# Sixteen batch slots in a memory-attention stage, with the mask as a product

## The edit

The stage is written out as 16 slots of one batch, followed by slots in which the last normalisations and stores drain. The mask of all batches is loaded once as 16 rows, turned into 0 or -1e30, and enters the scores as a first product of a selection matrix `pick` and `neg`. VectorE takes the maximum straight from the score bank, and exp reads that bank too, with the maximum as its bias. The context of batch n+1 is turned in slot n, by pieces of 128 rows (all four feature chunks of a piece in one bank), before the scores of batch n. The low parts of the context rows are made by GpSimd. Loads of x, layer norm and stores are by batch. Three context buffers and eight x buffers stand in place of two and of the group's. The exhibit leaves out the removed lines and the lists of semaphores; `since(engine, signal, n)` waits for event n of a signal.

```diff
@@ -2899,217 +2899,286 @@
 
     def memory():
 
...
+        ph, ctx = "me", ExitStack()
+        NT = B + 4
         scale = 1.0 / float(np.sqrt(D))
...
+        XR, CR = 8, 3
+        cin = [sb(f"{ph}_ctx{n}", [P, 3, D], F32, ctx) for n in range(CR)]
         ch, cl = ([sb(f"{ph}_c{s}{n}", [P, KC, S2E], F32R, ctx) for n in range(2)] for s in "hl")
         rh, rl = ([sb(f"{ph}_r{s}{n}", [P, 3, D], F32R, ctx) for n in range(2)] for s in "hl")
...
+        x = [sb(f"{ph}_x{n}", [S, D], F32, ctx) for n in range(XR)]
+        xh, xl = ([sb(f"{ph}_x{s}{n}", [P, KC, S], F32R, ctx) for n in range(2)] for s in "hl")
+        mask = sb(f"{ph}_mask", [B, S2], U8, ctx)
+        mf = sb(f"{ph}_mf", [B, S2], F32, ctx)
+        neg = sb(f"{ph}_neg", [B, S2E], F32R, ctx)
...
+        pick = sb(f"{ph}_pick", [B, B, S], F32R, ctx)
...
+        valid = sb(f"{ph}_valid", [S, B], F32, ctx)
         E = [sb(f"{ph}_e{n}", [S, S2], F32, ctx) for n in range(2)]
...
+        mx, nm, sm, rs, rv = ([sb(f"{ph}_{c}{n}", [S, 1], F32, ctx) for n in range(2)] for c in ("mx", "nm", "sm", "rs", "rv"))
         eh, el = (sb(f"{ph}_e{s}", [P, 3 * S], F32R, ctx) for s in "hl")
...
+        ctx_bank, score_bank, turn_bank, out_bank, x_bank = bank[0:3], bank[3], bank[4], bank[5:7], bank[7]
...
+        rows_of = lambda a, b_: a.rearrange("(b t) d -> b t d", t=S)[b_, :, :]
 
         def do_sp():
...
+            ctxv = t["ctx_2048"]
+            def load_ctx(b_):
+                c, s_ = cin[b_ % CR], ctx_in[b_ % CR].sem
+                sp.dma_start(c[:, 0:2, :], ctxv[b_, 0:2 * P, :].rearrange("(n p) d -> p n d", p=P)).then_inc(s_, 16)
+                sp.dma_start(c[0:KEYS[2], 2, :], ctxv[b_, 2 * P:S2, :]).then_inc(s_, 16)
+            def load_x(b_):
+                sp.dma_start(x[b_ % XR][:], rows_of(xs[4], b_)).then_inc(x_in[b_ % XR].sem, 16)
+            load_ctx(0)
+            load_x(0)
+            sp.dma_start(mask[:], t["mask_BxS2_bk0"]).then_inc(mask_in.sem, 16)
+            load_x(1)
+            load_ctx(1)
+            load_ctx(2)
+            for b_ in range(2, XR):
+                load_x(b_)
+            for n in range(NT):
+                if n == 4:
+                    load_next()
+                if CR <= n + 2 < B:
+                    b_ = n + 2
+                    since(sp, c_turned, 3 * (b_ - CR) + 2)
+                    since(sp, r_lo, b_ - CR)
+                    load_ctx(b_)
+                if 3 <= n < B + 3:
+                    b_ = n - 3
+                    since(sp, normed, b_)
+                    sp.dma_start(rows_of(xs[5], b_), x[b_ % XR][:]).then_inc(out_in[b_ % XR].sem, 16)
+                if XR <= n + 3 < B:
+                    since(sp, out_in[(n + 3) % XR], (n + 3) // XR - 1)
+                    load_x(n + 3)
 
         def do_pe():
...
+            def turn_ctx(b_):
+                since(pe, ctx_in[b_ % CR], b_ // CR)
+                for n in range(3):
+                    k_, kk = 3 * b_ + n, KEYS[n]
+                    since(pe, c_lo, k_ - 3)
+                    for k in range(KC):
+                        last = nc.tensor.transpose(ctx_bank[n][:, k * P:k * P + kk], cin[b_ % CR][0:kk, n, k * P:(k + 1) * P],
+                                                   ident[0:kk, 0:kk])
+                    last.then_inc(c_turned.sem, 1)
+            def turn_x(b_):
+                since(pe, x_in[b_ % XR], b_ // XR)
+                since(pe, x_lo, b_ - 1)
                 for k in range(KC):
...
+                    last = nc.tensor.transpose(x_bank[:, k * S:(k + 1) * S], x[b_ % XR][:, k * P:(k + 1) * P], ident[0:S, 0:S])
+                last.then_inc(x_turned.sem, 1)
+            def score(b_):
+                since(pe, x_lo, b_)
+                since(pe, c_lo, 3 * b_ + 2)
+                since(pe, exped, b_ - 1)
+                ps = score_bank[0:S, 0:S2E]
+                nc.tensor.matmul(ps, pick[:, b_, :], neg[:], start=True, stop=False, skip_group_check=True)
                 for k in range(KC):
...
+                    last = mm3(ps, xh[b_ % 2][:, k, :], xl[b_ % 2][:, k, :], ch[b_ % 2][:, k, :], cl[b_ % 2][:, k, :],
+                               False, k == KC - 1)
+                last.then_inc(scored.sem, 1)
+            def turn_e(b_):
+                since(pe, exped, b_)
+                since(pe, e_lo, b_ - 1)
                 for n in range(3):
...
+                    last = nc.tensor.transpose(turn_bank[0:KEYS[n], n * S:(n + 1) * S], E[b_ % 2][:, n * P:n * P + KEYS[n]],
+                                               ident[0:S, 0:S])
+                last.then_inc(turned.sem, 1)
+            def attend(b_):
+                since(pe, e_lo, b_)
+                since(pe, r_lo, b_)
+                since(pe, added, b_ - 2)
                 for n in range(3):
                     kk, s_ = KEYS[n], slice(n * S, (n + 1) * S)
...
+                    last = mm3(out_bank[b_ % 2][0:S, :], eh[0:kk, s_], el[0:kk, s_], rh[b_ % 2][0:kk, n, :],
+                               rl[b_ % 2][0:kk, n, :], n == 0, n == 2)
+                last.then_inc(attended.sem, 1)
+            turn_ctx(0)
+            turn_x(0)
+            since(pe, made, 7)
+            nc.tensor.matmul(turn_bank[0:S, 0:B], spread[:], chosen[:], start=True, stop=True,
+                             skip_group_check=True).then_inc(spread_full.sem, 1)
+            since(pe, weight, 0)
+            for n in range(NT):
+                if 1 <= n <= B:
+                    turn_e(n - 1)
+                if n + 1 < B:
+                    turn_x(n + 1)
+                    turn_ctx(n + 1)
+                if n < B:
+                    score(n)
+                if 1 <= n <= B:
+                    attend(n - 1)
 
         def do_act():
...
+            def ctx_hi(b_, n):
+                k_, kk = 3 * b_ + n, KEYS[n]
+                since(act, c_turned, k_)
+                since(act, scored, b_ - 2)
+                copy_hi(ch[b_ % 2][:, :, n * P:n * P + kk], ctx_bank[n][:].rearrange("p (k c) -> p k c", k=KC)[:, :, 0:kk])\
+                    .then_inc(c_hi.sem, 1)
+            def turned_hi(b_):
+                since(act, x_turned, b_)
+                since(act, scored, b_ - 2)
+                copy_hi(xh[b_ % 2][:], x_bank[:, 0:KC * S].rearrange("p (k s) -> p k s", k=KC)).then_inc(x_hi.sem, 1)
+            def rows_hi(b_):
+                since(act, ctx_in[b_ % CR], b_ // CR)
+                since(act, attended, b_ - 2)
+                copy_hi(rh[b_ % 2][:, 0:2, :], cin[b_ % CR][:, 0:2, :])
+                copy_hi(rh[b_ % 2][0:KEYS[2], 2, :], cin[b_ % CR][0:KEYS[2], 2, :]).then_inc(r_hi.sem, 1)
+            for n in range(3):
+                ctx_hi(0, n)
+            turned_hi(0)
+            rows_hi(0)
+            since(act, made, 7)
+            for n in range(NT):
+                if 1 <= n <= B:
+                    b_ = n - 1
+                    since(act, turned, b_)
+                    since(act, attended, b_ - 1)
+                    copy_hi(eh[:, 0:2 * S], turn_bank[:, 0:2 * S])
+                    copy_hi(eh[0:KEYS[2], 2 * S:3 * S], turn_bank[0:KEYS[2], 2 * S:3 * S]).then_inc(e_hi.sem, 1)
+                if n + 1 < B:
+                    turned_hi(n + 1)
+                    for k in range(3):
+                        ctx_hi(n + 1, k)
+                if n < B:
+                    since(act, negated, n)
+                    since(act, turned, n - 2)
+                    nc.scalar.activation(E[n % 2][:], score_bank[0:S, 0:S2], ACT.Exp, bias=nm[n % 2][:], scale=scale,
+                                         accum_out=sm[n % 2][:]).then_inc(exped.sem, 1)
+                if n + 1 < B:
+                    rows_hi(n + 1)
 
         def do_dve():
...
+            for z_ in ch + cl:
+                nc.vector.memset(z_[:, :, S2:S2E].bitcast(mybir.dt.uint32), 0).then_inc(made.sem, 1)
+            nc.vector.memset(neg[:, S2:S2E].bitcast(mybir.dt.uint32), 0).then_inc(made.sem, 1)
+            nc.vector.memset(spread[:], 1.0).then_inc(made.sem, 1)
+            nc.vector.tensor_copy(pick[:], ident[0:B, 0:B].unsqueeze(2).broadcast_to([B, B, S]))
+            since(dve, mask_in, 0)
+            nc.vector.tensor_copy(mf[:], mask[:]).then_inc(made.sem, 1)
+            since(dve, made, 6)
+            nc.vector.tensor_scalar(neg[:, 0:S2], mf[:], 1.0, 1e30, ALU.subtract, ALU.mult)
+            nc.vector.tensor_reduce(some[:], mf[:], AX, ALU.max).then_inc(recip.sem, 1)
+            since(dve, recip, 0)
+            nc.vector.tensor_scalar(chosen[:], ident[0:B, 0:B], some[:], None, ALU.mult).then_inc(made.sem, 1)
+            def ctx_lo(b_, n):
+                k_, kk = 3 * b_ + n, KEYS[n]
+                since(dve, c_hi, k_)
+                sub_lo(cl[b_ % 2][:, :, n * P:n * P + kk], ctx_bank[n][:].rearrange("p (k c) -> p k c", k=KC)[:, :, 0:kk],
+                       ch[b_ % 2][:, :, n * P:n * P + kk]).then_inc(c_lo.sem, 1)
+            def turned_lo(b_):
+                since(dve, x_hi, b_)
```

(116 more changed lines are left out.)

52 lines of the change are left out of this document (removed).

## What the kernel has to compute

```python
def _L1_xattn_ref(hidden_states, memory_tokens, memory_mask):
    B, S, D = hidden_states.shape
    scale = 1.0 / jnp.sqrt(jnp.asarray(D, hidden_states.dtype))
    scores = jnp.einsum('bsd,bmd->bsm', hidden_states, memory_tokens) * scale
    neg_inf = jnp.asarray(-1e+30, scores.dtype)
    scores = jnp.where(memory_mask[:, None, :], scores, neg_inf)
    attn = jax.nn.softmax(scores, axis=-1)
    readout = jnp.einsum('bsm,bmd->bsd', attn, memory_tokens)
    valid_b = jnp.any(memory_mask, axis=-1)
    out = jnp.where(valid_b[:, None, None], readout, jnp.zeros_like(readout))
    return out
...
    x = _layernorm(x + _L0_attn_ref(x, ...))
    x = _layernorm(x + _L0_xattn_ref(x, ctx_2048, mask_1xSxS2_ff0, ...))
    x = _layernorm(x + _L0_ffn_ref(x, ...))
    x = _layernorm(x + _L1_attn_ref(x, ...))
    x = _layernorm(x + _L1_xattn_ref(x, ctx_2048, mask_BxS2_bk0), axis=-1)
    x = _layernorm(x + _L1_ffn_ref(x, L1_ffn_w_fc, L1_ffn_w_proj), axis=-1)
```

## Where the time went without the edit

| what | value |
|---|---|
| time, median of 3 runs | 3277.67 us (3277.07 to 3279.28) |
| the profiled execution's own time | 3273.77 us |
| its span in the trace | 3272.0 us |
| granted TensorE clock, mean | 0.926 of full |
| TensorE matmul busy | 2815.0 us (86%) |
| VectorE busy | 2121.1 us (65%) |
| ScalarE busy | 1679.4 us (51%) |
| GpSimd busy | 1660.9 us (51%) |

### One profiled run, no edit

The page is one execution under the profiler, slowest core; times in us unless marked ns, Lnnn a source line. Parts: engine busy times, 40 slices in busy tenths (PEclk is TensorE's granted clock), DMA queues, the critical chain, the costliest instruction groups (busy, mean ns, idle before and its releaser), DMA issues. The chain is left out here.

```text
span 3272.0 us, 49538 instructions
## 1 busy us (share of the span) xinstructions
PE 2815.0 (86%) x16144; PEld 2521.0 (77%) x16144; DVE 2121.1 (65%) x4210; ACT 1679.4 (51%) x4263; POOL 1660.9 (51%) x2073
## 2 busy tenths in 40 slices
PE   5699999775999999985898899999999955659998
PEld 4578888664788888874898788888888844548998
DVE  3468887644777888886355477767776766764333
ACT  1056666502888887863554456566555523324222
POOL 0067777501776766663344478888887860000000
PEclk9899999876999999998899899999999976779999
DMA  3545555424333333332412312212121113323101
GB/s 126 182 134 156 159 152 152 138 87 149 119 112 111 111 98 109 99 116 61 121 47 66 118 52 96 69 44 89 44 78 41 48 59 107 109 80 107 41 26 31
DMA packets 218751, 314.50 MB, mean 96 GB/s; under 512 B 49042, under 2 KB 114678, under 8 KB 216406
## 3 DMA queue, kind: packets, MB, share of 16 engines
q1 hardware_dynamic: 218518, 311.58, 30.4%
HBM read 215.15 MB, written 96.37 MB: 95 GB/s over the span
## 5 line engine op out<-in xcount | busy, mean ns | idle before, releaser
L925 POOL TENSOR_TENSOR mh_quant_d<-mh_quant_a,mh_quant_d 128x512 f32<-128x512 f32 x208 | 277.2, 1333 | 17.4
L1000 ACT ACTIVATE mh_quant_d<-mh_quant_d 128x512 f32<-128x512 f32 x256 | 159.8, 624 | 119.6 <-POOL mh_quant_d L925 119.6
L903 DVE TENSOR_REDUCE mh_quant_err<-mh_quant_d 128x8 f32<-128x512 f32 x256 | 173.5, 678 | 38.2 <-ACT mh_quant_d L1000 36.3
L919 POOL TENSOR_SCALAR mh_quant_d<-mh_quant_a 128x512 f32<-128x512 f32 x208 | 132.7, 638 | 127.6 <-DVE mh_quant_err L903 80.0
L1645 PE MATMUL bank<-ga_eT,ga_v 128*128 128x400 f32 (+1 forms) x384 | 168.4, 520 | 29.8 <-DVE ga_zl L1831 29.6
L1602 PE MATMUL bank<-ga_xt,ga_wqh 128*128 128x400 f32 x512 | 177.4, 409 | 1.6 <-DVE ga_xt L164 1.6
L1795 ACT ACTIVATE ga_e<-ga_e,ga_nm 100x361 f32<-100x361 f32 x256 | 152.7, 597 | 39.1 <-DVE ga_nm L1890 37.8
L958 POOL TENSOR_TENSOR ga_quant_d<-ga_quant_a,ga_quant_near 128x512 f32<-128x512 f32 x128 | 165.3, 1291 | 14.0 <-DVE ga_quant_err L903 3.5
L1371 POOL TENSOR_TENSOR kv_krs<-kv_kms,minus_half 128x4 f32<-128x4 f32 x48 | 50.0, 1043 | 229.3 <-DVE kv_kms L1359 227.9
L2342 POOL TENSOR_TENSOR fq_var<-fq_mv,eps_ln 100x1 f32<-100x1 f32 x16 | 3.7, 230 | 319.4 <-DVE fq_mv L2285 319.4
L1791 ACT ACTIVATE ga_e<-ga_e,ga_rs 100x361 f32<-100x361 f32 x256 | 152.6, 596 | 18.6 <-DVE ga_rs L1872 18.6
(11 more groups left out here) (435 smaller groups left out, 10614.7 us busy)
## 6 DMA issues: line engine op xcount, KB each, us to landing
keys_turned<-kv_kt SPq DMA_DIRECT2D x16, 1448.0 KB
ga_kt<-keys_turned SPq DMA_DIRECT2D x64, 362.0 KB, 2.9
ga_xt<-x_turned SPq DMA_DIRECT2D x48, 400.0 KB, 5.1
mh_xt<-x_turned SPq DMA_DIRECT2D x48, 400.0 KB, 4.8
qkv<-m_rows SPq DMA_DIRECT2D x16, 1000.0 KB
kv_rows<-qkv SPq DMA_DIRECT2D x50, 320.0 KB, 3.4
raw<-x SPq DMA_DIRECT2D x64, 200.0 KB
kv_ctx<-in_ctx SPq DMA_DIRECT2D x32, 256.0 KB
```

The costliest lines, as they stand in the source:

```text
L903: nc.vector.tensor_reduce(self.of(self.err, i)[:, s, :], self.error(i, s), AX, ALU.add).then_inc(self.summed.sem, 1)
L925: nc.gpsimd.tensor_tensor(e, a[:], e, ALU.subtract).then_inc(self.diff.sem, 1)
L1000: nc.scalar.activation(self.error(i, s), self.error(i, s), ACT.Square).then_inc(self.squared.sem, 1)
```

## Timing with the edit

The kernel now needs 3.4% less time.

| | before | after |
|---|---|---|
| time, median | 3277.37 us (3272.37 to 3279.28, 4 runs) | 3163.57 us (3160.35 to 3165.9, 4 runs) |
| span of the profiled execution | 3272.0 us | 3158.5 us |
| the stage, from its first load to the first product of the next stage | 241.0 us | 127.1 us |
| TensorE matmul busy | 2815.0 us | 2777.5 us |
| VectorE busy | 2121.1 us | 2065.2 us |

The ratio of after to before is 0.9658, with a 95% interval of 0.9646 to 0.9671: 114 us less, where 84 us were forecast. The stage itself shrank by 113.9 us, which is all of it to within a microsecond.

The account below looks back on a forecast made before the run. Nearly full TensorE was to set slots of 8.2 us: sixteen make 131 us, loads and first turns 12 us, last batch and store 14 us, so 157 us of stage, 84 us less. Predicted 3194 us, between 3170 and 3228.

Parts of the forecast that it names:

- the ring between the engines: In the stage before: no engine full; exp waits for VectorE's mask and softmax steps, TensorE waits for VectorE to free banks.
- the 5.2 us for which a batch's exp waits: In each batch before: exp's wait for VectorE's mask and softmax steps, 82.5 us over 16 batches.
- the wait that the forecast named: In the stage before: TensorE waits for VectorE to free the banks; no size given.
- The forecast's slots: In the stage after: sixteen slots set by nearly full TensorE, 8.2 us each with waits, 131 us in all.
- loads and the last batch: At the stage's ends: loads and first turns about 12 us, the last batch and its smaller store 14 us.
- The clock was taken as 0.9: TensorE in the slots: granted clock about 0.9, from 0.85 at 58 us busy of 80 and 1.00 at 105 of 110.
- 6.9 us of products: TensorE in each slot: about 9.2 us a batch at clock 0.75, which is 6.9 us at full clock.
- 0.6 us of waits: In each slot: waits that take TensorE's 7.6 us to 8.2 us.
- What was credited to GpSimd: In each batch: GpSimd takes three subtractions of 1.33 us or less plus small variance steps, about 5 us, a slot of slack.
- The forecast's case for slower: In the slots: half clock, no overlap, 14.1 us each; stage 252 us, time 3289 us; chance of slower 0.04.

## Afterwards

### Why the prediction had the direction right and the size too small

**The mechanism was right.** It said that the pace before was set by the ring between the engines, in which each waits for the step before, that turning the context a slot ahead would let TensorE run without a pause, and that TensorE would then set the slot. The trace after shows it busy 89.98 of 90 us, with VectorE next at 83.98 us. The stage went from 241.0 to 127.1 us, and that is the whole change of 114 us. One reading was too simple: the 5.2 us for which a batch's exp waits were put down to VectorE's mask and softmax steps. Before the exp at 2756.67 us (rows below) the last score product ended at 2754.40 us, so that about half of the wait was for TensorE's scores. No term of the forecast's sum hung on it.

**The main cause is that TensorE no longer stops, and so no longer loses its clock.** From the first exp to the last, the stage took 200.35 us before and 95.19 us after, which is 105 of the 114 us. TensorE's share of it, before and after (its busy time comes first behind the length, its granted clock after the pair of each of the five engines):

```profile
2724.67:2925.02 200.35, 135.01 (x582) 107.30 (x582) 143.41 (x317) 68.29 (x162) 3.64 (x6) 0.75 0.31 93
```

```profile
2717.72:2812.91 95.19, 94.47 (x594) 78.95 (x595) 86.61 (x202) 63.87 (x146) 65.42 (x71) 1.00 0.51 162
```

About 65 us of idle time went, and with the clock at 1.00 instead of 0.75 some 40 us of busy time, although TensorE has one product more for each batch. What it waited for in the stage before (2702 to 2943 us; line, engine that ended the wait, us in all, times, longest):

```profile
PE bank L2986 <- DVE me_cl L164: 29.1, 16, 3.2
...
PE bank L168 <- DVE me_cl L164: 15.1, 16, 1.2
PE bank L427 <- DVE me_xl L164: 11.6, 4, 3.7
```

The first two are waits in every batch for the split of the context: once to get a bank back (the wait that the forecast named), once to begin the scores. The third is for the split of x, at the start of each group.

**A good part of it is the ends of the groups, which the forecast does not name.** Three exps of the timeline before, with the last score product ahead of the second one; between the second and the third lies the end of a group of four batches:

```profile
2745.59 0.51 ACT L3049 ACTIVATE me_e<-me_e 100x361 f32<-100x361 f32 x1 [5.07 <-DVE me_e L3089]
...
2753.90 0.50 PE L170 MATMUL bank<-me_ch,me_xl 128*100 128x362 f32 x1
...
2756.67 0.51 ACT L3049 ACTIVATE me_e<-me_e 100x361 f32<-100x361 f32 x1 [5.07 <-DVE me_e L3089]
...
2779.63 0.51 ACT L3049 ACTIVATE me_e<-me_e 100x361 f32<-100x361 f32 x1 [5.36 <-DVE me_e L3089]
```

Within a group, one exp follows the last by 10.8 us on average; over the three ends of groups it takes 22.96, 22.94 and 24.58 us, 38 us more in all. There the last batch's softmax and output products, the layer norm of four batches on VectorE and the split of the next x stand one behind the other. The change has no such ends. The forecast's slots had none either, but it took the pace before as one mean over the ends and the batches between them. No run does away with the groups alone, so the 38 us are a reading of the trace, not an experiment.

**Turning the context a slot ahead is shown by an experiment.** With each batch's context turned in its own slot and everything else of the change kept, the kernel took 3216.57 us, 53 us more, though VectorE had the same steps to do; TensorE idled 2.24 us a slot and its mean granted clock was 0.83. With that gap filled by useless turns the clock was 1.00 again and the time 3196.49 us. So out of 55 us of stage, 23 us were lost by products that ran at the lower of the two levels, 1.2 GHz instead of 2.4 GHz, and 32 us by the gap itself. Even so its slot of 10.30 us is hardly shorter than the 10.8 us of a batch within a group before, and yet its stage is 59 us shorter than before; the 38 us of the ends of the groups are the larger part of that. With mask and low rows both put back on VectorE and the rest of the change kept (16 slots, context and x turned a slot ahead), the kernel took 3210.50 us, so this order gives 64 of the 114 us, the ends of the groups included (the kernel before took 3274.91 us beside it).

**The rest is the mask as a product, because it keeps VectorE below TensorE.** With the order kept and the mask put back on VectorE the kernel took 3208.05 us, 44 us more than after. VectorE, busy for 6.08 us of each 6.46 us slot after the change, was then busy for 9.07 of 9.69 us: it set the slot, TensorE waited for exp, and the granted clock was 0.85. The mask's steps had been expected to add 2.0 us; beside GpSimd's subtractions two of them took 1.57 us longer. With the low rows put back instead, VectorE was busy for 7.26 of 7.66 us and the kernel took 3174.39 us, 11 us more: 1.9 us of subtractions came to VectorE, and 0.6 us of delay by GpSimd went. With both put back it was 9.13 of 9.71 us. So the slot follows VectorE's busy time where this exceeds TensorE's 6.46 us, and the two loads do not add up. In the kernel before, where no engine was full, moving the low rows to GpSimd changed nothing (ratio 1.0005). Whether the mask's place between scores and exp costs anything beside the length of its steps, no run shows.

**The term that was mis-sized is the slot: 8.2 us forecast, 6.46 us measured.** Over 16 slots that is 28 of the 30 us by which the forecast missed; loads and the last batch were forecast at 26 us, and about 24 us were measured (127.1 less 16 x 6.46). The slot's error has three parts:

- The clock was taken as 0.9, between stretches of 0.85 and 1.00 elsewhere in the kernel: 7.6 us for 6.9 us of products, 0.7 us a slot or 11 us. In the stretch of 0.85 TensorE was idle for 22 of 80 us, in that of 1.00 for 5 of 110 us. A slot in which TensorE is expected not to wait resembles the second; after the change the clock was 1.00.
- 0.6 us of waits were added on top, 10 us in all. There were none: maximum and exp (1.3 us) ended 0.2 us before TensorE came to need them, under 2.1 us of output products. The forecast gave no row for this term, and said itself that the two would hide there.
- The products were 6.46 us instead of 6.9 us, 7 us in all. The 6.9 us came from busy time before times the mean clock of 0.75. That mean counts the idle time of the window too, and so it doesn't say at which level the busy time was spent. With the context turned in its own slot, for instance, the clock was down for 3.4 of 10.3 us, all of it in busy time, and the mean over the whole slot was 0.83.

**What was credited to GpSimd was given back in part.** The forecast took about 1.9 us a batch off VectorE for the low rows. GpSimd's subtractions lengthen VectorE's own small steps in the same slot: the product of two 100 x 1 columns takes 608 ns beside them and 159 ns with the low rows on VectorE, and the normalisation 717 against 538 ns. That is 0.6 us a slot. It did not lengthen the slot, in which TensorE waited for nothing.

**The forecast's case for slower did not come near.** It needed a clock that stays at half and no overlap, 14.1 us a slot. Its 11.5 us of products are not the forecast's 6.9 us at half clock, which would be 13.8 us, but at 0.6. The worst order tried, with the context in its own slot, took 10.3 us.

### What to carry to other kernels

When a change lets TensorE run without a pause, cost its products at the upper clock, and add waits only for a named chain that outlasts the products covering it. Read the pace before within a group and over its end apart: here the ends alone cost 38 us. Before moving work off an engine, ask which engine will set the slot, and price its steps beside the neighbours that they will have: about 2 us a batch of VectorE work was worth 44 us as the mask, which GpSimd lengthened to 3.6 us, 11 us as the low rows, and nothing in a kernel where no engine was full. Where a pause can't be removed, it costs its own length and what the products behind it lose; here products that nobody uses, put into the pause, gave back 20 of 53 us.

### What the runs showed of the hardware that was not expected

**A pause of 1.0 us a slot left the clock alone, and longer ones did not.** With the low rows put back on VectorE, TensorE waited for exp about 1.0 us in each 7.66 us slot and its clock stayed at 1.00, where it had been expected to fall. With each batch's context turned in its own slot it paused 2.24 us in each 10.3 us, and part of each slot's products ran at the lower level, beginning some 1.4 us after it had resumed. With the mask put back on VectorE the pauses differed from slot to slot, and the products right behind a pause of 3.55 us were slow at once:

```profile
2765.29 0.49 PE L3017 MATMUL bank<-ident,me_e 100*128 100x100 f32 x3 [0.92 <-ACT me_e L3085]
...
2774.98 0.77 PE L3017 MATMUL bank<-ident,me_e 100*128 100x100 f32 x3 [3.55 <-ACT me_e L3085]
```

The Trainium skill says of a kernel that waits for a transfer in every tile ("TensorE: Matmul & The Clock Gate", HAM oscillation — how this bites in real kernels) that the wait drops the clock, and that the next tile begins cold. The traces agree on the cause, with a wait for another engine in place of the transfer, and behind the pause of 3.55 us also on the cold beginning; behind the pauses of 2.24 us the first products still ran at 0.33 us. What about a pause decides this, no run here separates.

**GpSimd and VectorE hold each other up over SBUF, the on-chip memory that both read.** With the mask put back on VectorE, its cast of the mask took 946 ns beside GpSimd's 1.3 us subtractions and 341 ns without them (low rows back on VectorE too), and its scale step 1317 against 350 ns. In the kernel after, the product of two 100 x 1 columns that began at 2764.08 us ended at 2764.80 us, with GpSimd's subtractions (2760.80 to 2764.78 us). It goes both ways: with the low rows on VectorE, GpSimd's small variance step took 1.08 us where it took 0.19 us in the kernel after, in the timeline of that run beside VectorE's two subtractions (1.79 us, the first of them about 1.19 us):

```profile
2758.21 1.79 DVE L164 TENSOR_TENSOR me_rl<-me_ctx,me_rh 128x1024 fp32r<-128x1024 f32 x2
...
2758.38 1.08 POOL L3169 TENSOR_TENSOR me_var<-me_mv,eps_ln 100x1 f32<-100x1 f32 x1 [5.62 <-DVE me_mv L3160]
```

The Trainium skill has a rule for it ("SBUF — State Buffer", Who interferes with whom): VectorE's casts and scalar operations can contend with GpSimd when they run in a two-port mode, and its operations with two inputs in SBUF contend with a GpSimd instruction that reads SBUF; in the two-port modes the one that was issued first keeps the shared ports for its whole instruction, and the other waits. The traces agree with it in which steps grew, and in that the product of two columns ended with the subtractions. The reduction of the scores and the low parts taken from PSUM (TensorE's banks), which have at most one input in SBUF, kept their times (524 and 585 ns, both times) with the low rows on either engine.
